# A maximum over partitions taken by TensorE transposes in place of GpSimd's all-reduce

## What was changed

The all-reduce on GpSimd is taken out. TensorE transposes the four 128 x 128 blocks of the folded maxima into bank 6 (`turn`); VectorE reduces them along the columns to 128 x 4 and negates them (`greatest`), and for odd units takes the smaller of that and the even unit's; TensorE transposes each of the four columns, broadcast to 128 x 128, back into bank 6 (`spread_out`); ScalarE copies the bank to SBUF (`place`). VectorE then adds the negated maximum where it subtracted the maximum.

```diff
@@ -943,12 +943,12 @@
 
 
 
-    ring, top, folded_top, greatest, q1, first, yT, gap, recip = bufs
+    ring, top, folded_top, neg, spread_top, q1, first, yT, gap, recip = bufs
     with k.stage() as (block, signal):
         scored, copied, shifted, exped, summed = (signal() for _ in range(5))
-        maxed, half_fold, joined, folded, placed = (signal() for _ in range(5))
+        maxed, half_fold, folded, turned, negated, spread, placed = (signal() for _ in range(7))
         queried, query_placed, differed, weighed = (signal() for _ in range(4))
-        evacuated, combined, totalled, divided, mixed, added = (signal() for _ in range(6))
+        evacuated, reduced, combined, totalled, divided, mixed, added = (signal() for _ in range(7))
 
         @block.tensor
         def _(pe):
@@ -971,6 +971,20 @@
                     if i == 1 or i == len(js) - 1:
                         mm.then_inc(scored, 1)
 
+            def turn(u):
+                pe.wait_ge(folded, u + 1)
+                if u:
+                    pe.wait_ge(placed, u)
+                for a in range(4):
+                    mm = pe.transpose(k.ps[:, 6, a * P:(a + 1) * P], folded_top[:, a * P:(a + 1) * P], k.ident[:])
+                mm.then_inc(turned, 1)
+
+            def spread_out(u):
+                pe.wait_ge(negated, u + 1)
+                for a in range(4):
+                    mm = pe.transpose(k.ps[:, 6, a * P:(a + 1) * P], neg[:, u % 4, a:a + 1].broadcast_to([P, P]), k.ident[:])
+                mm.then_inc(spread, 1)
+
             def values(s):
                 u, js = GROUP[s]
                 bank = 4 + u % 2
@@ -1000,6 +1014,8 @@
                 if s < len(GROUP):
                     score(s)
                 for u in range(UNITS):
+                    if s == LAST[u] + 2:
+                        spread_out(u)
                     if s == FIRST[u] + 5 and u % 2 == 0 and u + 2 < UNITS:
                         query(u // 2 + 1)
                     if s == LAST[u] + LAG + 3 and u % 2:
@@ -1007,11 +1023,20 @@
                 if 0 <= s - LAG - 1 < len(GROUP):
                     values(s - LAG - 1)
                 for u in range(UNITS):
+                    if s == LAST[u] + 1:
+                        turn(u)
                     if s == LAST[u] + LAG + 2 and u % 2:
                         total(u // 2)
 
         @block.scalar
         def _(act):
+            def place(u):
+                act.wait_ge(spread, u + 1)
+                if u >= 2:
+                    act.wait_ge(shifted, LAST[u - 2] + 1)
+                    act.wait_ge(differed, u // 2)
+                act.copy(spread_top[:, u % 2, :], k.ps[:, 6, :]).then_inc(placed, 1)
+
             def query(n):
                 if n >= 2:
                     act.wait_ge(scored, 2 * LAST[2 * n - 3] + 2)
@@ -1044,6 +1069,9 @@
 
             query(0)
             for s in range(len(GROUP) + LAG + 3):
+                for u in range(UNITS):
+                    if s == LAST[u] + 3:
+                        place(u)
                 if s < len(GROUP):
                     take(s)
                 if 0 <= s - LAG < len(GROUP):
@@ -1064,11 +1092,11 @@
                 dve.wait_ge(placed, u + 1)
                 full = [j for j in js if height(j) == P]
                 o = ring[:, s % RING, 0:len(full), :]
-                ins = dve.tensor_tensor(o, o, greatest[:, u % 2, None, :].broadcast_to([P, len(full), 512]), ALU.subtract)
+                ins = dve.tensor_tensor(o, o, spread_top[:, u % 2, None, :].broadcast_to([P, len(full), 512]), ALU.add)
                 if len(full) < len(js):
                     r = height(AT - 1)
                     o = ring[0:r, s % RING, len(full), :]
-                    ins = dve.tensor_tensor(o, o, greatest[0:r, u % 2, :], ALU.subtract)
+                    ins = dve.tensor_tensor(o, o, spread_top[0:r, u % 2, :], ALU.add)
                 ins.then_inc(shifted, 1)
 
             def maximum(s, p):
@@ -1083,8 +1111,6 @@
                 before = ring[0:r, (s - 1) % RING, 2 * p:2 * p + m, :] if i == 1 else o
                 if i > 1:
                     dve.wait_ge(maxed, behind[p])
-                elif u:
-                    dve.wait_ge(folded, u)
                 dve.tensor_tensor(o, before, ring[0:r, s % RING, 2 * p:2 * p + m, :], ALU.max).then_inc(maxed, 1)
                 made[0] += 1
                 behind[p] = made[0]
@@ -1093,20 +1119,23 @@
                 dve.wait_ge(maxed, made[0])
                 dve.tensor_tensor(top[:, 0], top[:, 0], top[:, 1], ALU.max).then_inc(half_fold, 1)
                 dve.wait_ge(half_fold, u + 1)
-                if u:
-                    dve.wait_ge(placed, u)
-                ins = dve.tensor_tensor(folded_top[:], top[:, 0, 0, :], top[:, 0, 1, :], ALU.max)
+                dve.tensor_tensor(folded_top[:], top[:, 0, 0, :], top[:, 0, 1, :], ALU.max).then_inc(folded, 1)
+
+            def greatest(u):
+                dve.wait_ge(turned, u + 1)
+                ins = dve.tensor_reduce(neg[:, u % 4, :], k.ps[:, 6, :].rearrange("p (a j) -> p a j", a=4), X, ALU.max, negate=True)
                 if u % 2:
-                    ins.then_inc(joined, 1)
-                    dve.wait_ge(joined, u // 2 + 1)
-                    ins = dve.tensor_tensor(folded_top[:], folded_top[:], greatest[:, 0, :], ALU.max)
-                ins.then_inc(folded, 1)
+                    ins.then_inc(reduced, 1)
+                    dve.wait_ge(reduced, u // 2 + 1)
+                    dve.wait_ge(negated, u)
+                    ins = dve.tensor_tensor(neg[:, u % 4, :], neg[:, u % 4, :], neg[:, u % 4 - 1, :], ALU.min)
+                ins.then_inc(negated, 1)
 
             def differ(n):
                 dve.wait_ge(placed, 2 * n + 2)
                 if n:
                     dve.wait_ge(evacuated, n)
-                dve.tensor_tensor(gap[:], greatest[0:CW, 0, :], greatest[0:CW, 1, :], ALU.subtract).then_inc(differed, 1)
+                dve.tensor_tensor(gap[:], spread_top[0:CW, 1, :], spread_top[0:CW, 0, :], ALU.subtract).then_inc(differed, 1)
 
             def evacuate(n):
                 dve.wait_ge(summed, LAST[2 * n] + 1)
@@ -1137,6 +1166,8 @@
 
             for s in range(len(GROUP) + LAG + 3):
                 for u in range(UNITS):
+                    if s == LAST[u] + 2:
+                        greatest(u)
                     if s == LAST[u] + 4 and u % 2:
                         differ(u // 2)
                     if s == LAST[u] + 7 and u % 2:
@@ -1157,15 +1188,6 @@
                         fold(GROUP[s][0])
             add(BLOCKS - 1)
 
-        @block.gpsimd
-        def _(pool):
-            for u in range(UNITS):
-                pool.wait_ge(folded, u + 1)
-                if u >= 2:
-                    pool.wait_ge(shifted, LAST[u - 2] + 1)
-                    pool.wait_ge(differed, u // 2)
-                pool.partition_all_reduce(greatest[:, u % 2, :], folded_top[:], P, RMAX).then_inc(placed, 1)
-
 
 def fold_weights(k, a):
 
@@ -1228,7 +1250,8 @@
         with a.unfolded:
             fold_weights(k, a)
         bufs = (k.sb("L0x_ring", [P, RING, 4, 512], ctx=ctx), k.sb("L0x_maxima", [P, 2, 2, 512], ctx=ctx),
-                k.sb("L0x_folded_maxima", [P, 512], ctx=ctx), k.sb("L0x_greatest", [P, 2, 512], ctx=ctx),
+                k.sb("L0x_folded_maxima", [P, 512], ctx=ctx), k.sb("L0x_minus_max", [P, 4, 4], ctx=ctx),
+                k.sb("L0x_spread", [P, 2, 512], ctx=ctx),
                 k.sb("L0x_q_context", [CD, 2, 512], ctx=ctx), k.sb("L0x_first_sums", [CW, 512], ctx=ctx),
                 k.sb("L0x_y_columns", [CW, 512], ctx=ctx), k.sb("L0x_gap", [CW, 512], ctx=ctx), k.sb("L0x_reciprocal", [P, 4], ctx=ctx))
         normalise_columns(k, k.x, k.z, k.zT)
```

## What the kernel has to compute

```python
def _L0_xattn_ref(x, context, Wq, Wk, Wv, Wout, bout):
    HEADS = 8
    DIM_HEAD = 128
    ATTN_MATRIX_SCALE = 1.5
    SCALE = DIM_HEAD ** (-0.5)
    ...
    sim = jnp.einsum('hid,hjd->hij', qh, kh) * SCALE
    mean = jnp.mean(sim, axis=-1, keepdims=True)
    sim = (sim - mean) * ATTN_MATRIX_SCALE + mean
    attn = jax.nn.softmax(sim, axis=-1)
    out = jnp.einsum('hij,hjd->hid', attn, vh)
    ...
    return jnp.einsum('bni,iq->bnq', out, Wout) + bout
```

## The kernel as it stood

| | before |
|---|---|
| time, median of two runs | 4804.85 us |
| profiled execution, time | 4800.62 us |
| profiled execution, span | 4798.9 us |
| mean granted TensorE clock | 0.861 |
| TensorE busy, whole span | 3625.6 us (76%) |
| VectorE busy, whole span | 3046.5 us (63%) |
| ScalarE busy, whole span | 1865.3 us (39%) |
| GpSimd busy, whole span | 400.9 us (8%) |
| the 32 all-reduces | 127.1 us, 3973 ns each |

### Profiler output for the unedited kernel

One profiled execution on the slowest core, in us unless ns is written; L12 is line 12 of the kernel. 1 busy time (PEld: TensorE's weight loads), 2 busy tenths in 40 slices (PEclk: granted clock), 3 DMA queues, 4 the chain that ended last, 5 costly groups with the idle time before them and its releaser, 6 DMA issues. The chain is left out here.

```text
span 4798.9 us, 54405 instructions
## 1 busy us (share of the span) xinstructions
PE 3625.6 (76%) x21668; PEld 1942.4 (40%) x21668; DVE 3046.5 (63%) x4267; ACT 1865.3 (39%) x2033; POOL 400.9 (8%) x162
## 2 busy tenths in 40 slices
PE   3699999999999935677777772666534785779669
PEld 2534444444444413233336452322222464545356
DVE  4466666666666766498885447699985445442541
ACT  1255555555555512244441332344431343331123
POOL 1000000001001000000000000144420000000000
PEclk8799999999999967699998995666666986888789
DMA  2000000000000000000002001000001000000000
GB/s 73 9 0 0 0 1 0 0 1 0 0 0 0 0 6 16 17 9 8 8 1 84 28 2 38 0 0 0 0 0 37 2 36 9 36 1 0 1 10 31
DMA packets 12879, 56.17 MB, mean 12 GB/s; under 512 B 2082, under 2 KB 2594, under 8 KB 11971
## 3 DMA queue, kind: packets, MB, share of 16 engines
q1 hardware_dynamic: 12626, 52.70, 3.7%
HBM read 48.89 MB, written 0.52 MB: 10 GB/s over the span
## 5 line engine op out<-in xcount | busy, mean ns | idle before, releaser
L970 PE MATMUL banks<-L0x_q_context,L0x_context 96*128 96x512 f32 (+1 forms) x1632 | 741.9, 596 | 10.8 <-ACT L0x_ring L1039 10.2
L981 PE MATMUL banks<-L0x_ring,L0x_context_rows 128*97 128x512 f32 (+1 forms) x1632 | 737.1, 594 | 1.8 <-ACT L0x_ring L1025 1.8
L1039 ACT COPY L0x_ring<-banks 128x1024 f32<-128x1024 f32 (+1 forms) x416 | 413.4, 996 | 646.2 <-PE banks L970 646.2
L1088 DVE TENSOR_TENSOR L0x_maxima<-L0x_maxima,L0x_ring 128x1024 f32<-128x1024 f32 (+1 forms) x288 | 342.6, 1194 | 261.2 <-ACT L0x_ring L1039 260.2
L1067 DVE TENSOR_TENSOR L0x_ring<-L0x_ring,L0x_greatest 128x2048 f32<-128x2048 f32 (+1 forms) x208 | 458.0, 2204 | 45.6 <-ACT L0x_ring L1039 45.6
L970 PEld LDWEIGHTS banks<-L0x_q_context,L0x_context 96*128 96x128 f32 (+1 forms) x1632 | 302.4, 188 | 413.9 <-issue 393.2
L981 PEld LDWEIGHTS banks<-L0x_ring,L0x_context_rows 128*97 128x97 f32 (+1 forms) x1632 | 263.7, 164 | 433.0 <-issue 429.7
L1025 ACT ACTIVATE L0x_ring<-L0x_ring 128x2048 f32<-128x2048 f32 (+1 forms) x208 | 384.5, 1849 | 8.6 <-DVE L0x_ring L1067 8.6
L1443 ACT ACTIVATE L1x_probs<-banks 128x2048 f32<-128x2048 f32 (+1 forms) x112 | 196.7, 1757 | 258.8 <-PE banks L1373 217.0
L1476 DVE TENSOR_REDUCE L1x_maxima<-banks 128x3 f32<-128x1203 f32 (+1 forms) x176 | 241.5, 1372 | 87.7 <-PE banks L1342 87.6
L1342 PE MATMUL banks<-L1x_k,L1x_q 32*128 32x401 f32 x1024 | 180.7, 589 | 119.8 <-DVE L1x_maxima L1476 104.9
(11 more groups left out here) (892 smaller groups left out, 5574.9 us busy)
## 6 DMA issues: line engine op xcount, KB each, us to landing
L1f_expert_weights<-in_L1f_experts SPq DMA_DIRECT2D x16, 512.0 KB, 8.1
L2f_expert_weights<-in_L2f_experts SPq DMA_DIRECT2D x8, 512.0 KB, 4.9
L3a_expert_weights<-in_L3a_experts SPq DMA_DIRECT2D x8, 512.0 KB, 4.9
L3f_expert_weights<-in_L3f_experts SPq DMA_DIRECT2D x8, 512.0 KB, 5.7
L1x_k<-L1x_k_rows SPq DMA_DIRECT2D x64, 50.0 KB
L0x_context_rows<-in_context_rows SPq DMA_DIRECT2D x1, 2448.0 KB, 31.4
L0x_context<-in_context SPq DMA_DIRECT2D x1, 2401.5 KB, 23.1
L1x_context<-in_context SPq DMA_DIRECT2D x4, 600.4 KB, 5.0
```

Of the source, the lines that this page charges most:

```text
L970: mm = pe.matmul(k.ps[0:height(j), i, :], c1[:, j * P:j * P + height(j)], q1[:, u // 2 % 2, :], start=True, stop=True)
L981: mm = pe.matmul(k.ps[0:CW, bank, :], rows1[0:height(j), j, :], ring[0:height(j), s % RING, i, :], start=s == FIRST[u] and i == 0, stop=s ...
L1039: act.copy(ring[0:r, s % RING, 2 * p:2 * p + len(pair), :], k.ps[0:r, 2 * p:2 * p + len(pair), :]).then_inc(copied, 1)
L1088: dve.tensor_tensor(o, before, ring[0:r, s % RING, 2 * p:2 * p + m, :], ALU.max).then_inc(maxed, 1)
```

## A guess before measuring

The prediction took TensorE to bound the first cross-attention, the changed stage. It added 28.4 us for 256 passes and 1 us to 4804.9 us, giving 4834 us, range 4820 to 4848.

## Measured

Slower: a run takes 0.82% more time than it did.

The changed kernel takes 4842.55 us, the median of two runs (4842.18 and 4842.92), against 4804.85 us: a ratio of 1.0082 with a 95% interval from 1.0057 to 1.0106, or 37.7 us more. Its profiled execution took 4841.5 us, with a span of 4839.8 us at a mean granted clock of 0.859.

A forecast was written before the change was run, and what follows sets the result against it.

The forecast's parts named there:

- TensorE sets the pace in the stage: In the first cross-attention, TensorE was taken to bound the time, busy 200.00 of 200 us at granted clock 1.00.
- freeing GpSimd buys nothing: Between 1000 and 1200 us GpSimd is busy only 16 us, so removing its work was to save no time.
- The price of a pass: Each added 128-column TensorE pass in the first cross-attention was to cost 0.111 us, 28.4 us for 256.
- the turn and the spread don't stall TensorE: Mid-stage, 7.2 us of TensorE work covers the turn's 4.5 us wait; 3.6 us of scores covers the spread's under 1.3 us.
- two pieces of TensorE work, 7.2 us: Ahead of each turn, TensorE was to have 3.6 us of scores or values twice, against a fold ending after 4.5 us.
- One stall of about 1.5 us at the end of the stage: At the end of the first cross-attention, with no scores left to fill, TensorE was to wait about 1.5 us once.
- the term of 1 us: The 1 us added to the sum after the passes' 28.4 us; the stall counted was about 1.5 us.
- The way to end not slower: Rival: the all-reduce slows VectorE, which secretly holds TensorE back; removal repays the passes, 4805 us; no separate chance given.
- the sentence that taking the all-reduce off GpSimd buys nothing: In each of 32 units, the maximum takes about 4 us, first needed over 20 us after the fold; removal saves nothing.

## Afterwards

### Why the prediction was right, and what it left out

The prediction was 4834 us, within 2%, in a range of 4820 to 4848; the measured 4842.55 us lies within it, 8.6 us above the point. The main cause of the slowdown is the one it named: 256 more passes on an engine that was already full. The stage went from 1474.7 to 1502.8 us, and with the passes alone added to the kernel before, the all-reduce kept and nobody waiting for them, it took 1502.4 us. The prediction had no term for the other 9.6 us (37.7 less 28.1), and that the time still fell in the range is owed to its width.

- That TensorE sets the pace in the stage and that freeing GpSimd buys nothing: right. TensorE was busy 200.00 of 200 us before and after, at clock 1.00, while GpSimd went from 16 to 0 us in them.
- The price of a pass, 0.111 us and 28.4 us in all: right. The stage grew by 28.1 us, 0.110 us for each of 256. With 186 of them left out it shrank by 19.5 us, 0.105 us each.
- That the turn and the spread don't stall TensorE in the middle of the stage: right. Four passes moved the next product by 0.43 to 0.44 us, with no idle time. The prediction counted two pieces of TensorE work, 7.2 us, between a unit's last scores and the turn; the order in the code has three, and in the changed kernel's trace the fold was over at 998.39 us and the turn began at 1005.10, so the margin was wider than forecast. With one pass of four kept, and all the waits, the stage was only some 1.3 us longer than its passes explain, and the whole change costs 0.4 us more there than the passes alone.
- One stall of about 1.5 us at the end of the stage: it is there, 0.98 us, and the wait for an exponential behind it fell from 1.81 to 1.07 us, so that the net is about 0.2 us. All of TensorE's idle time in the stage fell from 14.5 to 14.0 us, so the term of 1 us was too large.
- The way to end not slower, the all-reduce slowing VectorE: no sign of it. The 2048-element subtraction took 2287 ns on average in the stage before and the addition in its place 2282 ns, and the stage took as long with the all-reduce kept beside the passes, 1502.4 us, as without it, 1502.8 us.
- What failed is the sentence that taking the all-reduce off GpSimd buys nothing, where it was taken to cost nothing either. The stage held the first all-reduces of the program, and the first call has to wait for the setting up of GpSimd. The next stage's all-reduce now starts 5.7 us after its input is ready, on the path, and the stretch from the last add to the next norm grew from 8.0 to 13.1 us. With one small all-reduce put back where nobody waits, it took 7.8 us, though the whole kernel was no faster, 4844.7 us, as other stretches with unchanged code took longer. The trace of the kernel before showed the signs: two MODIFY_POOL_CONFIG at 238.2 us and the first all-reduce at 274.4 us, both of the line that the change deletes.
- The Trainium skill, GPSIMD Engine Reference, section 2.1 Instruction dispatch, says that the first call to a freshly loaded GpSimd kernel pays a load of about 6 us after MODIFY_POOL_CONFIG, with no instruction in the profile. The trace agrees: 6.1 us from the one to the other in the changed kernel, 6.0 us with the small all-reduce at the start.
- Of the remaining 4 us or so (37.7 less 28.1 and 5.1), the prediction had no term. They lie in stretches with unchanged code. Some of these scatter: one took 232.5 us at a granted clock of 0.83 and 239.2 us at 0.80 in two executions of the kernel before. Others repeat with the program: the layers behind the stage took 837 us twice before and 844 to 847 us in every other kernel run, the one with only passes added too; a later stretch took 992.3 us twice before and 988.9 and 988.0 us in the changed kernel; the rest of the changed layer took 80.7 us before and 81.4 us after. Together these three make 4.5 us in the first pair of profiles. What makes them differ is open; for the layers behind the stage it isn't the missing all-reduce.

### What to carry to other kernels

Moving work from an idle engine to a full one costs about the time it holds the full one, even with its waits hidden: here 28.1 us in the stage, and 27.7 us with the same passes and nobody waiting for them. Count it by the spacing of such instructions in the trace (0.11 us), not by their length (0.27 us). Before deleting an operation that looks free, see whether it is the first of its kind in the program: its set-up moves to the next one, which may stand on the path. A small early call, off the path, hid it again in its own stretch (7.8 us in place of 13.1), but the whole kernel did not get faster by it here, so measure it.

### What the runs showed of the hardware

- From MODIFY_POOL_CONFIG to GpSimd's first all-reduce passed 6.0 to 6.2 us in the four traces in which its input was ready. The configuration stands at the start of the block that holds the first call: with a small all-reduce put at the end of the stage it stood at 237.3 us, though the call came at 1698.5 us. After a first call at 244.7 us, the next one started at once, although GpSimd had been idle for 1498 us. It isn't made once for good: both kernels have a second pair ahead of a later layer, at 3914.1 us in the changed one, 23 us before its all-reduce, where it cost nothing that shows.
- A float32 transpose of 128 columns held TensorE for 0.105 to 0.110 us at granted clock 1.00, though its row gives it 0.27 us; between 512-column products it cost no more than that.
- Two executions of one unchanged program differed by 6.5 us in span, nearly all of it in one stretch (232.5 against 239.2 us) in which the granted clock was 0.83 and 0.80. That is a sixth of the effect that was to be explained here, and shows why stretches were compared and not spans alone.
